# A two-layer graph kernel on eight cores: the first layer's normalisation as one ScalarE pass a tile, its shift made by GpSimd

## The chip, the cores and the metric

One Trainium2 chip, all eight cores. Each core works through two of the 16 graphs, and nothing passes between cores. The metric is the device time of the slowest core in microseconds (us). The profile names the engines PE (TensorE), PEld (its weight loads), DVE (VectorE), ACT (ScalarE), POOL (GpSimd) and SP (SyncE, which here only issues DMAs).

## The reference, cut to what matters

```python
# 16 graphs, 512 nodes, 256 features
Ah = A + eye;  dh = rsqrt(sum(Ah, -1));  An = dh[:, :, None] * Ah * dh[:, None, :]
x = layernorm(x + relu(An @ x @ kernel + bias))            # first layer: its result is called x1 here
Xw = x @ Wv + bv;  e = leaky_relu(sj[:, None, :] + si[:, :, None] + ab, 0.2)
T = A * exp(e);    T = T / (sum(T, -1) + 1e-12)
H = x @ Wk[0] + T @ x @ Wk[1] + T @ T @ x @ Wk[2] + biases
out = layernorm(x + relu(H))                               # second layer
# layernorm(x) = (x - mean) / sqrt(var + 1e-5), row by row, no gain and no offset
```

## The kernel before

Nodes are cut into NB = 4 tiles of 128 rows, so every array has an index g (graph 0 or 1 of the core) and i (tile 0 to 3). Names such as x(0,2) below mean tile 2 of graph 0. The order on each engine is written out by hand: an engine works through its list in that order and waits, at the head of each step, on semaphores that other engines raise. Nothing overtakes on an engine.

Each matrix product runs as three float32r passes (high by high, high by low, low by high). ACT writes the high part (`*_hi`), DVE or POOL the low part (`*_lo`) as source minus high part. The eight PSUM banks are handed round by a fixed table.

The part that the change touches is the end of the first layer and the start of the second:

- PE `aggregate(g, i)` fills a bank (12 matmuls). DVE `make_h0` adds the self loop `loop` (which POOL's `add_loop_bias` has given its bias, two tiles at a time, L921), DVE `make_r0` (L639) does the relu and adds the input x, from two operands in SBUF. The result is r0.
- DVE `row_stats`, `moments`, `add_eps` (L645, L649, L653) give mean and variance; POOL `root` (L927) raises to the power -0.5, two tiles in one instruction, which gives rstd.
- `norm_x1` (L663) makes x1 = (r0 - mean) * rstd. PE `turn_x1` (L311) transposes it, two matmuls a tile; ACT `high_x1t` (L456) and DVE `low_x1t` (L658) take the transposed half h = 0 or 1 (two tiles each) out of PSUM; PE `x1_w2` and `x1_w10` multiply by the second layer's weights (6 matmuls each). Both halves of graph 0 come through this before graph 1.
- ACT then takes products out of PSUM (`high_v2` L460, `take_u` L464) and makes the edge scores: `leaky` (L476), `exps` (L486), then the high part of s, `high_s` (L491). DVE does `take_score`, `low_v2`, `make_s` (L683, two SBUF operands), `low_s` (L687).
- POOL meanwhile splits the second layer's weights, `low_w2s` (L954) and `low_w10` (L949, 1024 columns), and sums bias rows, `add_bk` (L963, twice). All of these read SBUF. `add_bias` (L939) adds to what `take_u` brought.
- The second layer's own end: after the last aggregation, POOL `make_shift` makes -mean * rstd for each tile (L933) and ACT `norm_out` (L505) writes the result as scale * r1 + shift in one pass.

Of the PE's order it matters that one list serves both graphs:

```python
            aggregate(1, 2)
            x1_w2(0, 0)
            turn_x1(0, 2)
            turn_x1(0, 3)
            aggregate(1, 3)
...
            x1_w10(0, 1)
            x1_w10(0, 2)
            for i in range(NB):
                turn_x1(1, i)
            x1_w10(0, 3)
            for i in range(NB):
                x1_w2(1, i)
```

Of the kernel before, what the change touches and what calls it, by code (L numbers as in the profile page):

```python
# [24 lines left out]
ALU = mybir.AluOpType  # L25
ACT = mybir.ActivationFunctionType
# [11 lines left out]
def graph_layers(nc, x, x_t, adj_t, kern, bias, w2, w1, w0, wv_t, small, bk, out):  # L38
# [18 lines left out]
    with ExitStack() as ctx:  # L57
# [6 lines left out]
        def per_graph(make, name, *shape_dt):  # L64
            return [make(f"{name}_{g}", *shape_dt) for g in range(GRAPHS)]
# [41 lines left out]
        def per_layer(name, shape):  # L107
            return [[sb(f"{name}_{layer}_{g}", shape) for g in range(GRAPHS)] for layer in range(2)]

        stats, mean_var = per_layer("stats", [P, NB, 6]), per_layer("mean_var", [P, NB, 2])  # L110
        var_eps, rstd = per_layer("var_eps", [P, NB]), per_layer("rstd", [P, NB])
        shift = per_graph(sb, "shift", [P, NB])


        e_exp, e_leaky = sb("e_exp", [P, NB, N]), sb("e_leaky", [P, NB, N])
# [42 lines left out]
        def layer_sems(name):  # L158
# [1 line left out]

        stat_done, moment_done, eps_done, rstd_done = (
            layer_sems(n) for n in ("stat_done", "moment_done", "eps_done", "rstd_done"))
        shift_done = per_graph(sem, "shift_done")
        last_out_done = sem("last_out_done")

        def rows(i):
# [268 lines left out]
        def _(act):  # L435
# [18 lines left out]
            def high_x1t(g, h):  # L454
                act.wait_ge(turn_done[g], h + 1)
                act.activation(x1t_hi[g][:, :, columns(h)], turned(g, h), ACT.Copy).then_inc(x1t_hi_done[g], 1)  # L456
# [43 lines left out]
                act.activation(xt_hi[g][:, f, :], xt[g][:, f, :], ACT.Copy).then_inc(xt_hi_done[g], 1)  # L500

            def norm_out(g, i):
                act.wait_ge(shift_done[g], i + 1)
                act.wait_ge(r0_done[g], NB)
                act.activation(xin[g][:, i, :], r1[g][:, i, :], ACT.Identity, scale=rstd[1][g][:, i:i + 1],  # L505
                               bias=shift[g][:, i:i + 1]).then_inc(out_done[g], 1)

            def load_exp():

# [33 lines left out]
            high_w2s()  # L543
            for i in range(NB):
                high_xkd(1, i)
            for i in range(NB):
                self_loop(1, i)
            high_w10()
            high_x1t(0, 0)
            high_x1t(0, 1)  # L550
            for i in range(NB):
                high_v2(0, i)
            take_u(0, 0)
            leaky(0, 0)
            leaky(0, 1)
# [39 lines left out]
        def _(dve):  # L595
# [60 lines left out]
            def low_x1t(g, h):  # L656
                dve.wait_ge(x1t_hi_done[g], h + 1)
                dve.tensor_tensor(x1t_lo[g][:, :, columns(h)], turned(g, h), x1t_hi[g][:, :, columns(h)].bitcast(F32),  # L658
                                  ALU.subtract).then_inc(x1t_lo_done[g], 1)

            def norm_x1(g, i):
                dve.wait_ge(rstd_done[0][g], i + 1)
                dve.tensor_scalar(x1[g][:, i, :], r0[g][:, i, :], mean_var[0][g][:, i, 0:1], rstd[0][g][:, i:i + 1],  # L663
                                  ALU.subtract, ALU.mult).then_inc(x1_done[g], 1)

            def take_score(g, i):
                dve.wait_ge(xw2_done[g], i + 1)
# [110 lines left out]
            add_eps(0, 0, 0, 2)  # L778
            for i in range(NB):
                low_xkd(1, i)  # L780
            norm_x1(0, 0)
            norm_x1(0, 1)
            make_h0(0, 3)
            make_r0(0, 2)
            make_r0(0, 3)
# [4 lines left out]
            add_eps(0, 0, 2, 2)  # L790
            low_x1t(0, 0)
            make_h0(1, 0)
            norm_x1(0, 2)
            norm_x1(0, 3)
            make_h0(1, 1)
            make_r0(1, 0)
            make_r0(1, 1)
# [17 lines left out]
            add_eps(0, 1, 2, 2)  # L815
            for i in range(3):
                low_v2(0, i)
            for i in range(NB):
                norm_x1(1, i)
            make_s(0, 0)  # L820
            make_s(0, 1)
            low_v2(0, 3)
# [83 lines left out]
        @block.gpsimd  # L906
        def _(pool):
            def root_degrees(g, i):
                pool.wait_ge(const_done, 5)
                pool.wait_ge(deg1_done[g], i + 2)  # L910
                pool.tensor_tensor(dh[g][:, i:i + 2], deg1[g][:, i:i + 2], minus_half[:, 0:2], ALU.pow)\  # L911
                    .then_inc(dh_done[g], 2)

            def square_roots(g):
                pool.wait_ge(dh_done[g], NB)
                pool.tensor_tensor(dh2[g][:, :], dh[g][:, :], dh[g][:, :], ALU.mult).then_inc(dh2_done[g], 1)

# [12 lines left out]
            def make_shift(g, i):  # L930

                pool.wait_ge(rstd_done[1][g], i + 1)
                pool.tensor_scalar(shift[g][:, i:i + 1], mean_var[1][g][:, i:i + 1, 0], rstd[1][g][:, i:i + 1], -1.0,  # L933
                                   ALU.mult, ALU.mult).then_inc(shift_done[g], 1)
# [12 lines left out]
            def low_w10():
                pool.wait_ge(w10_hi_done, 1)
                pool.tensor_tensor(w10_lo[:, :, :], w10_raw, w10_hi[:, :, :].bitcast(F32), ALU.subtract)\  # L949
                    .then_inc(w10_lo_done, 1)  # L950

            def low_w2s():
                pool.wait_ge(w2s_hi_done, 1)
                pool.tensor_tensor(w2s_lo[:, :, :], w2s_raw, w2s_hi[:, :, :].bitcast(F32), ALU.subtract)\  # L954
                    .then_inc(w2s_lo_done, 1)

            def add_bk(k):

                if k == 1:
                    pool.wait_ge(ld_bk, 16)  # L960
                else:
                    pool.wait_ge(bias1_done, k - 1)
                pool.tensor_tensor(bias1[:, :], bk_rep[:, 0, :] if k == 1 else bias1[:, :], bk_rep[:, k, :], ALU.add)\  # L963
                    .then_inc(bias1_done, 1)

            def set_constants():
                pool.memset(ident[:, :], 0.0).then_inc(const_done, 1)
                pool.memset(ones[:, :], 1.0).then_inc(const_done, 1)
                pool.memset(minus_half[:, :], -0.5).then_inc(const_done, 1)
                pool.memset(ones_r[:, :].bitcast(F32), 1.0).then_inc(const_done, 1)  # L970
# [12 lines left out]
            square_roots(1)
            root(0, 0, 0, 2)
            low_w2s()
            add_loop_bias(1, 0)
            root(0, 0, 2, 2)
            add_loop_bias(1, 2)
            low_w10()
            add_bk(1)  # L990
            add_bk(2)
            root(0, 1, 0, 2)
            root(0, 1, 2, 2)
            for i in range(NB):
                add_bias(0, i)
            for i in range(3):
                add_bias(1, i)
            for i in range(NB):
                low_v1(1, i)
            root(1, 0, 0, 1)  # L1000
            add_bias(1, 3)
            make_shift(0, 0)
            root(1, 0, 1, 1)
            root(1, 0, 2, 1)
            make_shift(0, 1)
            make_shift(0, 2)
# [56 lines left out]
```

## Time and profile before

| | |
|---|---|
| time, median of 3 runs | 92.01 us (91.43 to 92.31) |
| the profiled execution's own time | 91.97 us |
| its span on the slowest core (core 7) | 90.2 us |
| spans of the eight cores | 85.0 to 90.2 us |
| busy: PE, DVE, ACT, POOL | 75.0, 68.7, 45.2, 33.8 us |
| matmuls and weight loads | 492 each |

The span runs from the first to the last instruction of a core; the time of an execution has 1.8 us more around it. All eight cores run the same program, so a stage takes the same time on each unless a transfer or PE's clock differs. A timeline row gives start, duration, engine, line, operation, output and inputs, a count, and in brackets the idle time before it with its releaser. Rows of several instructions on one line are merged, and one instruction starts a little before the one ahead of it ends, so a merged row is shorter than the sum of its parts.

### The profile page before, as it was taken

What the parts mean: (1) busy time and instruction counts of PE and PEld (TensorE: products, weight loads), DVE (VectorE), ACT (ScalarE), POOL (GpSimd) and SP (SyncE); (2) the same over time, 40 slices, a digit from 0 to 9 for tenths busy, and PEclk for the clock granted to TensorE, in tenths of its full rate; (3) what the DMA queues carried; (4) which work ended last, traced back from release to release, by engine and by line L of the source; (5) the groups of instructions that cost most, each with busy time, mean ns of one, the idle gap of its engine ahead of it and who ended that gap; (6) DMA issues with size and microseconds to landing.
All of it is one profiled execution on the core that took longest, in us unless ns stands there. A gap on an engine that the chain in (4) does not pass through costs nothing.

```text
span 90.2 us, 1540 instructions; the slowest of 8 cores (85.0 to 90.2 us)
## 1 busy us (share of the span) xinstructions
PE 75.0 (83%) x492; PEld 68.3 (76%) x492; DVE 68.7 (76%) x199; ACT 45.2 (50%) x91; POOL 33.8 (37%) x54
## 2 busy tenths in 40 slices
PE   3974934999999869719999999999999999999500
PEld 3753612999989749609988879889999999999500
DVE  2074838088349999999699965996999788999950
ACT  6032561299303882002239899999965152037150
POOL 3000002400094971994009433004170058766550
PEclk9999997557999999997599999999999999999998
DMA  0969988996972000000000000000000000000533
GB/s 1 225 148 336 197 218 133 305 200 176 330 292 116 11 0 0 0 0 0 0 0 11 0 0 0 0 0 0 7 4 0 0 4 0 7 0 0 233 116 116
DMA packets 4424, 7.18 MB, mean 80 GB/s; under 512 B 576, under 2 KB 2240, under 8 KB 4416
## 3 DMA queue, kind: packets, MB, share of 16 engines
q1 hardware_dynamic: 4416, 7.08, 28.1%
q8 instruction: 4, 0.07, 0.3%
q14 instruction: 4, 0.03, 0.1%
HBM read 6.03 MB, written 1.05 MB: 79 GB/s over the span
## 4 chain that ended last, share of the span: by engine, by line
PE 49%; DMA 15%; DVE 13%; SPq 10%; issue 5%; POOL 3%; POOLq 1%; ACT 1%; DVEq 0%; ACTq 0%
PE bank L230 16%; PE bank L232 16%; PE bank L231 15%; DMA bias<-in_bias 15%; SPq L192 6%; DVE x L663 5%; SPq L188 2%; DVE r_lo L626 1%; PE bank L311 1%; POOL r L921 1%; DVE r L639 1%; PE bank L349 1%; DVE r L633 1%; SPq L199 1%; SPq L204 1%
## 5 line engine op out<-in xcount | busy, mean ns | idle before, releaser
L230 PE MATMUL bank<-r_hi,m_hi 128*128 128x256 f32 x64 | 18.4, 287 | 0.4 <-DVE r_lo L626 0.4
L232 PE MATMUL bank<-r_hi,m_lo 128*128 128x256 f32 x64 | 18.2, 285 | 0.0
L231 PE MATMUL bank<-r_lo,m_hi 128*128 128x256 f32 x64 | 18.2, 284 | 0.0
L230 PEld LDWEIGHTS bank<-r_hi,m_hi 128*128 128x128 f32 x64 | 12.2, 191 | 0.7 <-issue 0.6
L232 PEld LDWEIGHTS bank<-r_hi,m_lo 128*128 128x128 f32 x64 | 12.3, 192 | 0.0
L231 PEld LDWEIGHTS bank<-r_lo,m_hi 128*128 128x128 f32 x64 | 12.2, 191 | 0.1
L939 POOL TENSOR_TENSOR u<-u,bias 128x256 f32<-128x256 f32 x8 | 7.1, 891 | 12.0 <-ACT u L464 11.9
L927 POOL TENSOR_TENSOR rstd<-var_eps,minus_half 128x1 f32<-128x1 f32 (+1 forms) x12 | 7.2, 599 | 11.8 <-DVE var_eps L653 11.6
L438 ACT ACTIVATE m_hi<-at 128x512 fp32r<-128x512 f32 x8 | 5.1, 632 | 8.4 <-DMA at<-in_adj_t 8.1
L612 DVE TENSOR_TENSOR m_lo<-at,m_hi 128x512 fp32r<-128x512 f32 x8 | 5.5, 690 | 4.8 <-ACT m_hi L438 4.6
L230 PE MATMUL bank<-v_hi,m_hi 128*128 128x258 f32 x32 | 9.1, 283 | 0.0
L232 PE MATMUL bank<-v_hi,m_lo 128*128 128x258 f32 x32 | 9.0, 281 | 0.0
L231 PE MATMUL bank<-v_lo,m_hi 128*128 128x256 f32 x32 | 8.9, 280 | 0.0
L505 ACT ACTIVATE xin<-r,shift,rstd 128x256 f32<-128x256 f32 x7 | 4.0, 596 | 8.6 <-POOL shift L933 8.6
L911 POOL TENSOR_TENSOR dh<-deg,minus_half 128x2 f32<-128x2 f32 x4 | 2.7, 700 | 14.8 <-DVE deg L620 14.8
L921 POOL TENSOR_TENSOR r<-r,bias 128x512 f32<-128x512 f32 x4 | 5.1, 1297 | 7.7 <-DMA bias<-in_bias 7.7
L663 DVE TENSOR_SCALAR x<-r,mean_var,rstd 128x256 f32<-128x256 f32 x8 | 7.4, 974 | 0.0
L683 DVE TENSOR_TENSOR at<-at,e_exp 128x512 f32<-128x512 f32 x8 | 5.9, 736 | 1.3 <-ACT e_exp L486 1.2
L230 PE MATMUL bank<-w_hi,t_hi 128*128 128x512 f32 x16 | 6.5, 409 | 0.0
L645 DVE BATCH_NORM_STATS2 stats<-r 128x6 f32<-128x256 f32 x16 | 6.5, 419 | 0.0
L232 PE MATMUL bank<-w_hi,t_lo 128*128 128x512 f32 x16 | 6.3, 393 | 0.0
L231 PE MATMUL bank<-w_lo,t_hi 128*128 128x512 f32 x16 | 6.2, 391 | 0.0
(97 smaller groups left out, 209.4 us busy)
## 6 DMA issues: line engine op xcount, KB each, us to landing
at<-in_adj_t SPq DMA_DIRECT2D x8, 256.0 KB, 9.3
xt<-in_x_t SPq DMA_DIRECT2D x4, 256.0 KB, 7.0
xin<-in_x SPq DMA_DIRECT2D x2, 512.0 KB, 11.8
e_leaky<-in_w SPq DMA_DIRECT2D x2, 256.0 KB, 10.5
out<-xin SPq DMA_DIRECT2D x1, 512.0 KB, 2.9
out<-xin SPq DMA_DIRECT2D x4, 128.0 KB, 1.9
bk_rep<-in_bk SPq DMA_DIRECT2D x1, 384.0 KB, 8.9
kern_raw<-in_kern SPq DMA_DIRECT2D x2, 128.0 KB, 3.7
```

The costliest lines, as they stand in the source:

```text
L192: sp.dma_start(at[g][:, j, :], adj_t[g, :, j, :]).then_inc(ld_at[g][j], 16)
L230: pe.matmul(dst[:, 0:r_hi.shape[-1]], l_hi, r_hi, start=(start and n == 0), stop=False)
L231: pe.matmul(dst[:, 0:r_lo.shape[-1]], l_hi, r_lo, start=False, stop=False)
L232: last = pe.matmul(dst[:, 0:r_hi.shape[-1]], l_lo, r_hi, start=False, stop=(stop and n == len(terms) - 1))
L438: act.activation(ah_hi[g][:, j, :], at[g][:, j, :], ACT.Copy).then_inc(ah_hi_done[g], 1)
L612: dve.tensor_tensor(ah_lo[g][:, j, :], at[g][:, j, :], ah_hi[g][:, j, :].bitcast(F32), ALU.subtract)\
L645: dve.bn_stats(stats[layer][g][:, i, :], src[:, i, :]).then_inc(stat_done[layer][g], 1)
L663: dve.tensor_scalar(x1[g][:, i, :], r0[g][:, i, :], mean_var[0][g][:, i, 0:1], rstd[0][g][:, i:i + 1], ALU.subtract, ALU.mult).then_inc(x1 ...
L683: dve.tensor_tensor(at[g][:, j, :], at[g][:, j, :], e_exp[:, j, :], ALU.mult).then_inc(s_done[g], 1)
L921: pool.tensor_tensor(loop[g][:, i:i + 2, :], loop[g][:, i:i + 2, :], bias0[:, :].unsqueeze(1).to_broadcast([P, 2, F]), ALU.add)\
L927: pool.tensor_tensor(rstd[layer][g][:, i:i + n], var_eps[layer][g][:, i:i + n], minus_half[:, 0:n], ALU.pow).then_inc(rstd_done[layer][g], n)
L939: pool.tensor_tensor(u10[g][:, i, 1, :], u10[g][:, i, 1, :], bias1[:, :], ALU.add)\
```

## The change

x1 is no longer made by DVE as (r0 - mean) * rstd with two per-row operands. POOL's `make_shift` now serves both layers and takes a layer, a graph, a first tile and a count; right behind each first-layer `root` it makes the shifts of the same two tiles. ACT makes x1 as rstd * r0 + shift, the form of `norm_out`. Eight instructions leave DVE, eight come to ACT and eight to POOL. The second layer's shifts keep their places on POOL.

```diff
+            def norm_x1(g, i):
+                act.wait_ge(shift_done[0][g], i + 1)
+                act.activation(x1[g][:, i, :], r0[g][:, i, :], ACT.Identity, scale=rstd[0][g][:, i:i + 1],
+                               bias=shift[0][g][:, i:i + 1]).then_inc(x1_done[g], 1)
@@ ACT's list
                 high_xkd(1, i)
+            norm_x1(0, 0)
+            norm_x1(0, 1)
             for i in range(NB):
                 self_loop(1, i)
             high_w10()
             high_x1t(0, 0)
+            norm_x1(0, 2)
+            norm_x1(0, 3)
             high_x1t(0, 1)
             for i in range(NB):
                 high_v2(0, i)
+            for i in range(NB):
+                norm_x1(1, i)
             take_u(0, 0)
             leaky(0, 0)
@@ DVE
-            def norm_x1(g, i):
-                dve.wait_ge(rstd_done[0][g], i + 1)
-                dve.tensor_scalar(x1[g][:, i, :], r0[g][:, i, :], mean_var[0][g][:, i, 0:1], rstd[0][g][:, i:i + 1],
-                                  ALU.subtract, ALU.mult).then_inc(x1_done[g], 1)
@@ POOL
+            def make_shift(layer, g, i, n):
+                pool.wait_ge(rstd_done[layer][g], i + n)
+                for k in range(i, i + n):
+                    pool.tensor_scalar(shift[layer][g][:, k:k + 1], mean_var[layer][g][:, k:k + 1, 0],
+                                       rstd[layer][g][:, k:k + 1], -1.0, ALU.mult, ALU.mult)\
+                        .then_inc(shift_done[layer][g], 1)
@@ POOL's list
             root(0, 0, 0, 2)
+            make_shift(0, 0, 0, 2)
             low_w2s()
             add_loop_bias(1, 0)
             root(0, 0, 2, 2)
+            make_shift(0, 0, 2, 2)
             add_loop_bias(1, 2)
             low_w10()
...
             root(0, 1, 0, 2)
+            make_shift(0, 1, 0, 2)
             root(0, 1, 2, 2)
+            make_shift(0, 1, 2, 2)
```

Where the instructions land, engine by engine. DVE, from the low part of xk of graph 1 (`r_lo`) to the relu-and-add of graph 1 (L639 before, L650 now); r_0, x_0 and t_lo are r0, x1 and the low part of transposed x1. Before:

```order
L626 SCALAR_TENSOR_TENSOR r_lo<-bank,dh,r_hi 128x256 x4
L663 TENSOR_SCALAR x_0<-r_0,mean_var_0,rstd_0 128x256 x2
L633 SCALAR_TENSOR_TENSOR r_0<-bank,dh,r_0 128x256
L639 SCALAR_TENSOR_TENSOR r_0<-r_0,xin 128x256 x2
L645 BN_STATS stats_0<-r_0 128x6 x2
L649 BN_AGGR mean_var_0<-stats_0 128x2 x2
L653 TENSOR_SCALAR var_eps_0<-mean_var_0 128x2
L658 TENSOR_TENSOR t_lo<-bank,t_hi 128x2x256
L633 SCALAR_TENSOR_TENSOR r_1<-bank,dh,r_1 128x256
L663 TENSOR_SCALAR x_0<-r_0,mean_var_0,rstd_0 128x256 x2
L633 SCALAR_TENSOR_TENSOR r_1<-bank,dh,r_1 128x256
L639 SCALAR_TENSOR_TENSOR r_1<-r_1,xin 128x256 x2
```

The same stretch of DVE now:

```order
L644 SCALAR_TENSOR_TENSOR r_0<-bank,dh,r_0 128x256
L650 SCALAR_TENSOR_TENSOR r_0<-r_0,xin 128x256 x2
L656 BN_STATS stats_0<-r_0 128x6 x2
L660 BN_AGGR mean_var_0<-stats_0 128x2 x2
L664 TENSOR_SCALAR var_eps_0<-mean_var_0 128x2
L669 TENSOR_TENSOR t_lo<-bank,t_hi 128x2x256
L644 SCALAR_TENSOR_TENSOR r_1<-bank,dh,r_1 128x256 x2
L650 SCALAR_TENSOR_TENSOR r_1<-r_1,xin 128x256 x2
```

Both pairs of L663 are gone, and the two make_r0 of graph 1 follow the low part directly. ACT, from the high part of xk of graph 1 to the first take_u, now (before, the three rows of L510 are not there):

```order
L444 ACTIVATE r_hi<-bank,dh 128x256 x4
L510 ACTIVATE x_0<-r_0,shift_0,rstd_0 128x256 x2
L451 ACTIVATE r_1<-bank,dh_1 128x256 x4
L524 ACTIVATE w_hi<-e_leaky 128x1024
L456 ACTIVATE t_hi<-bank 128x2x256
L510 ACTIVATE x_0<-r_0,shift_0,rstd_0 128x256 x2
L456 ACTIVATE t_hi<-bank 128x2x256
L460 ACTIVATE v_hi<-bank 128x256 x4
L510 ACTIVATE x_1<-r_1,shift_1,rstd_1 128x256 x4
L464 ACTIVATE u_0<-bank 128x512
```

The last four x1 tiles stand ahead of take_u(0,0) and all score work. POOL, from the first root to the weights' low part, now (before, without the L934 rows):

```order
L927 TENSOR_TENSOR rstd_0<-var_eps_0,minus_half 128x2
L934 TENSOR_SCALAR shift_0<-mean_var_0,rstd_0 128x1 x2
L956 TENSOR_TENSOR w2s_lo<-e_exp,w2s_hi 128x516
L921 TENSOR_TENSOR r_1<-r_1,bias 128x512
L927 TENSOR_TENSOR rstd_0<-var_eps_0,minus_half 128x2
L934 TENSOR_SCALAR shift_0<-mean_var_0,rstd_0 128x1 x2
L921 TENSOR_TENSOR r_1<-r_1,bias 128x512
L951 TENSOR_TENSOR w_lo<-e_leaky,w_hi 128x1024
```

Each pair of shifts stands ahead of a long POOL instruction that was there before.

## Rows read from the trace of the kernel before

**Rows 1.** The page's chain that ended last, core 7, by line.

```profile
PE bank L230 16%; PE bank L232 16%; PE bank L231 15%; DMA bias<-in_bias 15%; SPq L192 6%; DVE x L663 5%; SPq L188 2%; DVE r_lo L626 1%; PE bank L311 1%; POOL r L921 1%; DVE r L639 1%; PE bank L349 1%; DVE r L633 1%; SPq L199 1%; SPq L204 1%
```

**Rows 2.** Span and mean granted PE clock of two cores.

```profile
core 1: 90.1 us, clock 0.931
core 7: 90.2 us, clock 0.940
```

**Rows 3.** Waits of core 1 from 27.5 us: total us, times, longest.

```profile
PE bank L311 <- DVE x L663: 3.3, 3, 1.9
```

**Rows 4.** Timeline of core 1, DVE.

```profile
32.50 1.88 DVE L663 TENSOR_SCALAR x<-r,mean_var,rstd 128x256 f32<-128x256 f32 x2
...
37.49 3.69 DVE L663 TENSOR_SCALAR x<-r,mean_var,rstd 128x256 f32<-128x256 f32 x2
...
41.50 1.43 DVE L639 SCALAR_TENSOR_TENSOR r<-r,xin 128x256 f32<-128x256 f32 x2
...
46.88 0.25 DVE L653 TENSOR_SCALAR var_eps<-mean_var 128x2 f32<-128x2 f32 x2
...
48.03 1.80 DVE L663 TENSOR_SCALAR x<-r,mean_var,rstd 128x256 f32<-128x256 f32 x4
```

**Rows 5.** Timeline of core 1, POOL.

```profile
31.65 1.29 POOL L954 TENSOR_TENSOR w2s_lo<-e_exp,w2s_hi 128x516 fp32r<-128x516 f32 x1
...
37.40 1.28 POOL L921 TENSOR_TENSOR r<-r,bias 128x512 f32<-128x512 f32 x1
38.64 2.39 POOL L949 TENSOR_TENSOR w_lo<-e_leaky,w_hi 128x1024 fp32r<-128x1024 f32 x1
...
41.84 0.80 POOL L963 TENSOR_TENSOR bias<-bias,bk_rep 128x256 f32<-128x256 f32 x1
47.19 1.36 POOL L927 TENSOR_TENSOR rstd<-var_eps,minus_half 128x2 f32<-128x2 f32 x2 [4.54 <-DVE var_eps L653]
```

**Rows 6.** Busy time by stretch, core 1: stretch, length, PE, PEld, DVE, ACT, POOL, clock, DMA.

```profile
38.30:41.30 3.00, 0.63 (x4) 0.21 (x4) 3.00 (x3) 0.00 (x0) 3.00 (x3) 1.00 0.00 0
41.80:45.20 3.40, 3.38 (x28) 3.17 (x27) 3.40 (x12) 0.64 (x2) 0.80 (x1) 1.00 0.02 5
...
52.60:84.60 32.00, 31.99 (x244) 30.75 (x244) 28.23 (x85) 19.42 (x41) 13.11 (x20) 1.00 0.03 11
```

**Rows 7.** Timeline of core 1, PE: x1_w2(0,2) and x1_w2(1,0) begin.

```profile
43.91 0.39 PE L230 MATMUL bank<-w2s_hi,t_hi 128*128 128x258 f32 x1
...
52.56 0.39 PE L230 MATMUL bank<-w2s_hi,t_hi 128*128 128x258 f32 x1
```

**Rows 8.** Timeline of core 1, ACT.

```profile
31.89 1.62 ACT L451 ACTIVATE r<-bank,dh 128x256 f32<-128x256 f32 x4 [0.27 <-DVE r_lo L626]
33.41 1.05 ACT L519 ACTIVATE w_hi<-e_leaky 128x1024 fp32r<-128x1024 f32 x1
...
45.13 1.25 ACT L460 ACTIVATE v_hi<-bank 128x256 fp32r<-128x256 f32 x4 [2.76 <-DVE score L668]
47.05 0.60 ACT L464 ACTIVATE u<-bank 128x512 f32<-128x512 f32 x1 [0.66 <-PE bank L232]
...
50.68 1.09 ACT L456 ACTIVATE t_hi<-bank 128x512 fp32r<-128x512 f32 x2 [0.35 <-PE bank L311]
```

**Rows 9.** Timeline of core 7, ACT and POOL: two norm_out, two make_shift.

```profile
81.05 1.09 ACT L505 ACTIVATE xin<-r,shift,rstd 128x256 f32<-128x256 f32 x2 [1.51 <-POOL shift L933]
...
84.95 0.50 POOL L933 TENSOR_SCALAR shift<-mean_var,rstd 128x1 f32<-128x1 f32 x2
```

**Rows 10.** The same view of core 7.

```profile
41.90:45.30 3.40, 3.40 (x18) 3.40 (x18) 2.59 (x11) 0.70 (x3) 0.00 (x0) 0.50 0.00 0
```

**Rows 11.** Timeline of core 7, POOL.

```profile
30.72 1.31 POOL L954 TENSOR_TENSOR w2s_lo<-e_exp,w2s_hi 128x516 fp32r<-128x516 f32 x1
```

**Rows 12.** The same view of core 5, in the loading phase.

```profile
8.10:11.50 3.40, 0.02 (x1) 0.00 (x0) 0.22 (x1) 0.88 (x2) 0.00 (x0) 1.00 0.97 310
11.50:14.90 3.40, 2.78 (x7) 2.24 (x8) 3.01 (x5) 2.50 (x5) 0.00 (x0) 0.50 1.05 369
```

More of the change, by code:

```diff
@@ L111, in graph_layers @@
         var_eps, rstd = per_layer("var_eps", [P, NB]), per_layer("rstd", [P, NB])
-        shift = per_graph(sb, "shift", [P, NB])
+        shift = per_layer("shift", [P, NB])
         e_exp, e_leaky = sb("e_exp", [P, NB, N]), sb("e_leaky", [P, NB, N])
@@ L162, in graph_layers @@
             layer_sems(n) for n in ("stat_done", "moment_done", "eps_done", "rstd_done"))
-        shift_done = per_graph(sem, "shift_done")
+        shift_done = layer_sems("shift_done")
         last_out_done = sem("last_out_done")
@@ L502, in norm_out @@
             def norm_out(g, i):
-                act.wait_ge(shift_done[g], i + 1)
+                act.wait_ge(shift_done[1][g], i + 1)
                 act.wait_ge(r0_done[g], NB)
                 act.activation(xin[g][:, i, :], r1[g][:, i, :], ACT.Identity, scale=rstd[1][g][:, i:i + 1],
-                               bias=shift[g][:, i:i + 1]).then_inc(out_done[g], 1)
+                               bias=shift[1][g][:, i:i + 1]).then_inc(out_done[g], 1)
+            def norm_x1(g, i):
+                act.wait_ge(shift_done[0][g], i + 1)
+                act.activation(x1[g][:, i, :], r0[g][:, i, :], ACT.Identity, scale=rstd[0][g][:, i:i + 1],
+                               bias=shift[0][g][:, i:i + 1]).then_inc(x1_done[g], 1)
             def load_exp():
@@ L780, in _ @@
                 low_xkd(1, i)
-            norm_x1(0, 0)
-            norm_x1(0, 1)
             make_h0(0, 3)
@@ L792, in _ @@
             make_h0(1, 0)
-            norm_x1(0, 2)
-            norm_x1(0, 3)
             make_h0(1, 1)
@@ L817, in _ @@
                 low_v2(0, i)
-            for i in range(NB):
-                norm_x1(1, i)
             make_s(0, 0)
@@ L928, in root @@
                                    ALU.pow).then_inc(rstd_done[layer][g], n)
[L930 to L934, printed above, removed]
+            def make_shift(layer, g, i, n):
[4 more added lines that the diff above has]
+                        .then_inc(shift_done[layer][g], 1)
             def add_bias(g, i):
@@ L1001, in _ @@
             add_bias(1, 3)
-            make_shift(0, 0)
+            make_shift(1, 0, 0, 1)
             root(1, 0, 1, 1)
             root(1, 0, 2, 1)
-            make_shift(0, 1)
-            make_shift(0, 2)
+            make_shift(1, 0, 1, 1)
+            make_shift(1, 0, 2, 1)
             root(1, 0, 3, 1)
-            make_shift(0, 3)
+            make_shift(1, 0, 3, 1)
             root(1, 1, 0, 1)
             root(1, 1, 1, 1)
-            make_shift(1, 0)
-            make_shift(1, 1)
+            make_shift(1, 1, 0, 1)
+            make_shift(1, 1, 1, 1)
             root(1, 1, 2, 1)
-            make_shift(1, 2)
+            make_shift(1, 1, 2, 1)
             root(1, 1, 3, 1)
```

## The prediction

> **What bounds the kernel now.** I read the page's chain first. Half of it is PE's three matmul lines, but one line of another engine stands out: L663, the instruction that the change removes, with 5% [rows 1]. Then the spans: cores 1 and 7 are the slowest, within 0.1 us [rows 2]. I work on core 1, because its clock was full through the stretch in question, and come back to core 7 for what the clock costs. Its waits say where L663 hurts: PE waited 3.3 us in three places for x1, longest 1.9 [rows 3].
>
> The timeline shows why. Alone, an x1 tile takes DVE about 0.45 us: the four of graph 1 took 1.80 [rows 4]. The pair x(0,2), x(0,3) took 3.69. POOL's L921 ran until 37.40 + 1.28 = 38.68 and its L949 until 38.64 + 2.39 = 41.03 [rows 5], and the DVE pair ended at 37.49 + 3.69 = 41.18. So each DVE tile ended only after the long POOL instruction beside it. The first pair did the same beside L954 (1.88 us). And it happened to another DVE line: the two make_r0 at 41.50 took 1.43 us and ended at 42.93, 0.3 after L963's end at 42.64. That row decides this prediction, since make_r0 stays on DVE.
>
> The Trainium skill ("SBUF — State Buffer", Who interferes with whom) states that DVE and GpSimd share one pair of ports exclusively, that DVE takes it in a two-port mode and also with two SBUF inputs while GpSimd reads SBUF, and that ScalarE waits for nobody. The rows agree for both kinds, 3.69 us and 1.43 us. By this rule the x1 pass is free on ACT and make_r0 is not; if only the L663 form collided, the sum would be that of rival 2 below.
>
> Behind this stage PE is full: 31.99 of 32.00 us from 52.60 to 84.60 [rows 6]. What x1_w2(1,0), at 52.56 [rows 7], gains or loses is kept to the end. ACT is as tight: in its timeline no row from 50.68 to 66.5 has idle time ahead of it, save the 0.35 us at 50.68 itself [rows 8].
>
> **The change part by part (core 1).** Prices: two shifts 0.50 us on POOL (0.24 for each further one); two x1 passes 1.09 on ACT, of which each holds the next back by 0.49 [rows 9]. These are the same forms on the same shapes.
>
> *x(0,0), x(0,1).* POOL's shifts start where L954 started, 31.65, so they are there at 31.9 and 32.1. ACT runs the passes from 31.95 to 33.03; DVE ended its pair at 34.38. PE no longer waits and gains 1.0 us here. ACT's self_loop (31.89) and high_w10 (33.41) move back by 1.04 [rows 8], so high_x1t(0,0) can start at 35.4 and DVE's low part is ready at 36.7. PE gets to x1_w2(0,0) about 0.9 earlier than before.
>
> *Statistics of tiles 2 and 3.* DVE goes on at 32.50 without L663. make_r0(0,2) meets L954, now 32.1 to 33.4, and ends at 33.7; make_r0(0,3) slips in at 33.6, before POOL's next L921, which waits for self_loop(1,1) until 33.8. add_eps starts at 35.0, POOL's root at 35.3, the shifts at 36.0, ACT's passes run from 36.3 to 37.4. PE transposes at 37.5 (before, DVE's pair ended at 41.18), and aggregate(1,3) starts 3.6 us earlier. Read no further, the change is worth over 3 us.
>
> *Where that goes.* POOL's L921 now starts at 36.46 and L949 at 37.7, ending at 40.1. DVE: low_x1t(0,0) to 36.7, two make_h0 (one operand in PSUM, not held up), then make_r0(1,0) at 37.4, held until L921's end (done 38.0), and make_r0(1,1) at 37.9, held for the whole of L949: it ends at 40.4. The long stall isn't removed. It moves from x(0,3) to make_r0(1,1), 0.95 us earlier because POOL is earlier. low_x1t(0,1) stands behind it, so x1_w2(0,2) starts at 41.35 in place of 43.91 [rows 7], after a PE wait of 1.2. From here to add_eps of graph 1 DVE does what it did, all of it earlier by 42.93 - 40.38 = 2.55: add_eps at 44.33 in place of 46.88 [rows 4].
>
> *x(1,0) to x(1,3).* Before: root pair at 47.19, 0.3 behind add_eps, and DVE's four passes beside ACT's take_u(0,0) at 47.05. Now POOL: root 44.64, shifts 45.29 and 45.53, root 45.77 (a root is 0.67 of the pair's 1.36 in [rows 5]), shifts 46.42 and 46.66. ACT has finished high_v2 by 44.0 (46.38 less 2.55), and PE has the product for take_u ready at 44.4. But ACT's list has the x1 passes first: it stands idle until 45.59, passes at 45.59, 46.08, 46.72 and 47.21, and **take_u(0,0) starts at 47.70, not 47.05**. Queued behind it are two leaky, exps, take_u, exps: with it 3.15 us of ACT work without a wait. high_x1t(1,0) starts at 50.85, before 50.68. The second exps ends at 50.98 in place of 50.33, so make_s(0,1) on DVE ends some 0.2 later than it did, then low_v2(0,3), then low_x1t(1,0), done at 52.75. **x1_w2(1,0) starts at 52.8 against 52.56: 0.25 us later.** All 2.55 us are gone into ACT's list. Ends for this term: -0.2 if a pass holds ACT by 0.38 (the pace of the PSUM copies, 33.41 - 31.89 over four [rows 8]) in place of 0.49, since 4 x 0.11 is 0.45; +0.75 if the shifts of this path cost twice what rows 9 show. I take +0.25, from the row of the same form.
>
> *What it does to PE's clock.* From x1_w2(0,2) to the end of x1_w10(0,3) PE has 8.4 us of work: 43.91 to 52.56 less a short wait [rows 7]. Starting at 41.35 it is through at 49.75, and has nothing until 52.8: **3.0 us without a matmul**. Before, the emptiest stretch was 38.3 to 41.3, with 0.63 of 3.0 us busy [rows 6]. Behind that stretch the clock of core 7 fell to half, 0.50 for 3.4 us [rows 10], and core 5's too; core 1's didn't (1.00, [rows 6]). In the loading phase core 5 had one matmul in 3.4 us and ran the next 3.4 at 0.50 [rows 12]. The new gap is emptier than the one that took two cores of eight, so I expect it to take most. Price: at half clock 18 matmuls went in 3.4 us, at full clock 28 [rows 6, 10]; 10 matmuls at 0.12 are 1.2 us. Core 7 as a whole: it was 0.93 ahead of core 1 at L954 (30.72 in [rows 11], 31.65 in [rows 5]) and ended 0.1 behind it, so it lost 1.0. I take 1.1. It now falls where PE is full, so nothing hides it. Its ends are 0, the clock that core 1 kept, and 1.2.
>
> *Cover.* The 0.66 us of ACT idle before take_u(0,0) [rows 8] were the room for these passes, and that isn't enough. DVE is rid of eight instructions, but past 50 us it isn't what PE waits for.
>
> **Sum.** Core 1: 90.1 + 0.25 + 1.1 = 91.45. Around the span lie 91.97 - 90.2 = 1.8, which gives 93.2. The execution's own 91.97 stands at the runs' median 92.01, so there is no further correction. Core 7 loses its old fall and takes the new one: 90.2 - 1.0 + 1.35 = 90.6, below core 1.
>
> **The rivals.**
> 1. *The clock stays up on the slowest core*: 90.1 + 0.25 + 1.8 = 92.2, no change. For it: core 1 kept its clock through the old gap.
> 2. *Faster: make_r0(1,1) isn't held by L949.* DVE reaches it before POOL starts L949, or slips in between two POOL instructions. Then add_eps comes at 43.1, take_u(0,0) at 46.45, x1_w2(1,0) at 51.5, a gain of 1.0 to 1.1: 90.9 if the clock also holds, 92.0 if not. It decides at L949's start: DVE must be 0.25 us earlier. Against it: L921 stands right ahead of L949 and holds make_r0(1,0) as well, so a later POOL makes DVE later too; and both L639 of [rows 4] were held. Here I also count a shorter ACT list than I reckon.
> 3. *Slower still: POOL's L921 gets ahead of make_r0(0,3)*, at 33.8 against my 33.6. Then the statistics come 1.1 later, L949 ends at 41.25, and everything to x1_w2(1,0) moves by 1.15: 94.3.
> 4. *The stall was the cost and goes*, the plain reading of rows 1 and 3: 3.3 us of waits less, 88.7. It needs room in ACT's list, and [rows 8] show that there is none behind 50.68; I give it no chance beyond rival 2's.
>
> **How the numbers follow.** Forecast (stall moves, ACT late, clock falls on the slowest core) 0.50; rival 1 0.22; rival 2 0.18; rival 3 0.10. A measurement of this kernel tells about 1%, 0.9 us, from no change: 91.1 and 92.9 are the bounds. Of the forecast's 0.50 I put 0.08 under 92.9 (a fall that partly lies in the gap itself costs less); rival 1 is no change; of rival 2 0.15 is faster. Faster 0.15, same 0.33, slower 0.52. The range goes from rival 2 at 90.9 to 94.2, between the forecast's upper end (90.1 + 1.0 + 1.2 + 1.8 = 94.1) and rival 3.
>
> **What the profile after would show.** Right: no L663; the second make_r0 of graph 1 over 2 us long and ending with POOL's 1024-column instruction; ACT idle before x(1,0), waiting for POOL's shift; take_u(0,0) 16.7 us behind the start of POOL's first rstd (before 47.05 - 31.00 = 16.05); PE idle about 3 us ahead of x1_w2(1,0), and half clock behind that on several cores. Wrong: make_r0(1,1) at 0.4 us, take_u(0,0) over 0.5 earlier than before, or PE's gap under 2 us. What would overturn the sum without any of these: transfers that land otherwise, since cores 1 and 7 are last through their loading phase.

## The result and the profile after

| | time, us | ratio to before, 95% interval |
|---|---|---|
| before, 16 runs | 91.92 median (90.98 to 93.04) | 1 |
| changed, 16 runs | 92.84 median (91.79 to 94.19) | 1.0117 [1.0077, 1.0157] |
| changed, profiled execution | 92.62, span 90.8 | |

The change makes the kernel 1.2% slower, and the interval leaves out 1. Medians are over all executions and ratios only over those that the chip ran in its faster state, so the two need not divide out. The forecast was 93.2 us, 1.2 us above before; measured are 0.9 us between the medians, 1.1 us by the ratio. The median of 92.84 us stands just under the 92.9 that the prediction had set as the bound of "no change". The page of the changed kernel, core 1: busy time of each engine, the clock row, the chain by line:

```profile
PE 74.9 (82%) x492; PEld 68.3 (75%) x492; DVE 64.6 (71%) x191; ACT 49.3 (54%) x99; POOL 36.5 (40%) x62
...
PEclk9999975999999999999999555999999999999975
...
DMA xin<-in_x 15%; PE bank L230 13%; PE bank L232 12%; PE bank L231 12%; DVE r L650 5%; SPq L192 5%; SPq L188 3%; POOL rstd L927 2%; ACT r L451 2%; DVE r_lo L637 1%; DVE r L644 1%; DVE t_lo L669 1%; ACT e_exp L486 1%; DVE stats L656 1%; POOL shift L934 1%
```

L663's 5% of [rows 1] are gone, and another DVE line, L650, has 5% in its place: make_r0. The clock row shows 555 in the middle. The waits of core 1 from 27 us:

```profile
DVE at L689 <- ACT e_exp L486: 5.2, 3, 4.7
PE bank L230 <- DVE t_lo L669: 4.8, 3, 3.1
...
ACT x L510 <- POOL shift L934: 3.1, 4, 1.9
```

PE waits nowhere for x1 any more (3.3 us in [rows 3]). It waits 4.8 us for t_lo, 3.1 of them in one place, and ACT waits for POOL's shifts.

Cores enter this stage at different times (POOL's first first-layer root between 25.9 and 31.0 us before, 25.7 and 29.3 after), so from here times are **counted from that root**: it starts at 27.96 on core 1 after, at 31.00 before. Timeline of core 1, POOL:

```profile
27.96 0.69 POOL L927 TENSOR_TENSOR rstd<-var_eps,minus_half 128x2 f32<-128x2 f32 x1
28.74 0.50 POOL L934 TENSOR_SCALAR shift<-mean_var,rstd 128x1 f32<-128x1 f32 x2
29.20 1.30 POOL L956 TENSOR_TENSOR w2s_lo<-e_exp,w2s_hi 128x516 fp32r<-128x516 f32 x1
...
33.75 1.28 POOL L921 TENSOR_TENSOR r<-r,bias 128x512 f32<-128x512 f32 x1
35.00 2.61 POOL L951 TENSOR_TENSOR w_lo<-e_leaky,w_hi 128x1024 fp32r<-128x1024 f32 x1
...
42.15 0.70 POOL L927 TENSOR_TENSOR rstd<-var_eps,minus_half 128x2 f32<-128x2 f32 x1 [2.86 <-DVE var_eps L664]
42.96 0.50 POOL L934 TENSOR_SCALAR shift<-mean_var,rstd 128x1 f32<-128x1 f32 x2
```

And DVE of the same core:

```profile
34.45 3.44 DVE L650 SCALAR_TENSOR_TENSOR r<-r,xin 128x256 f32<-128x256 f32 x2
...
38.15 0.67 DVE L669 TENSOR_TENSOR t_lo<-bank,t_hi 128x512 fp32r<-128x512 f32 x1
...
41.84 0.25 DVE L664 TENSOR_SCALAR var_eps<-mean_var 128x2 f32<-128x2 f32 x2
...
49.92 1.27 DVE L669 TENSOR_TENSOR t_lo<-bank,t_hi 128x512 fp32r<-128x512 f32 x2
```

The pair L650 is make_r0(1,0) and (1,1). Taken singly they are 0.87 and 2.65 us long; the last end of the pair, 34.45 + 3.44 = 37.89, is 0.3 behind the end of L951 (35.00 + 2.61 = 37.61). This is the pattern of L663 in [rows 4, 5], on another instruction. The low part behind it, L669 at 38.15, is what x1_w2(0,2) waited for. ACT of the same core:

```profile
40.09 1.26 ACT L460 ACTIVATE v_hi<-bank 128x256 fp32r<-128x256 f32 x4 [4.21 <-DVE score L674]
43.26 1.09 ACT L510 ACTIVATE x<-r,shift,rstd 128x256 f32<-128x256 f32 x2 [1.90 <-POOL shift L934]
44.51 1.09 ACT L510 ACTIVATE x<-r,shift,rstd 128x256 f32<-128x256 f32 x2 [0.16 <-POOL shift L934]
45.51 0.57 ACT L464 ACTIVATE u<-bank 128x512 f32<-128x512 f32 x1
...
48.65 1.09 ACT L456 ACTIVATE t_hi<-bank 128x512 fp32r<-128x512 f32 x2
```

ACT stands idle 1.90 us ahead of x(1,0), and take_u(0,0) (L464) starts at 17.55, against 16.05 in [rows 8]. PE of the same core, the last matmul of x1_w10(0,3) and the first of x1_w2(1,0):

```profile
47.15 0.40 PE L232 MATMUL bank<-w_hi,t_lo 128*128 128x512 f32 x1
50.65 0.58 PE L230 MATMUL bank<-w2s_hi,t_hi 128*128 128x258 f32 x1 [3.10 <-DVE t_lo L669]
```

So x1_w2(1,0) starts at 22.69 against 21.56 before. Then the clock. Busy time by stretch of core 1 (columns as in [rows 6]), the gap and what follows it:

```profile
47.30:50.60 3.30, 0.25 (x2) 0.00 (x0) 2.50 (x5) 3.30 (x7) 0.72 (x1) 0.88 0.00 0
50.70:54.10 3.40, 3.40 (x16) 3.40 (x17) 1.41 (x4) 3.27 (x8) 1.89 (x2) 0.50 0.00 0
```

The same view of core 3, which kept its clock behind the same gap:

```profile
48.60:51.90 3.30, 0.29 (x2) 0.00 (x0) 2.46 (x5) 3.30 (x7) 0.72 (x1) 1.00 0.00 0
52.00:55.40 3.40, 3.40 (x26) 3.35 (x27) 1.80 (x7) 3.40 (x10) 1.49 (x2) 1.00 0.00 0
```

16 matmuls against 26 in 3.4 us: at the lower level (0.50, which is 1.2 GHz, of 2.4) PE does 10 fewer. From the root to the end of the core's span (span less root):

| kernel, profiled execution | cores with full clock behind the gap | cores that fell to half |
|---|---|---|
| before | 59.1 (0 to 4), 59.3 (6) | 60.07, 60.08 (5, 7; old gap) |
| changed | 60.1 to 60.3 (0, 3, 4, 5) | 61.8, 61.5, 61.8 (2, 6, 7); 62.9 (1, half for 6.8 us) |

### The profile page after: what moved, and what is told of

It reads as the page before. It is cut to its first block, busy times and chain, and to the rows that moved or that the text cites. A ratio compares the mean times of both kernels' runs of the same rounds, so it can differ in the third digit from the quotient of the medians.

```text
span 90.8 us, 1548 instructions; the slowest of 8 cores (87.2 to 90.8 us)
## 1 busy us (share of the span) xinstructions
PE 74.9 (82%) x492; PEld 68.3 (75%) x492; DVE 64.6 (71%) x191; ACT 49.3 (54%) x99; POOL 36.5 (40%) x62
## 4 chain that ended last, share of the span: by engine, by line
PE 38%; DMA 15%; DVE 15%; SPq 10%; ACT 8%; issue 5%; POOL 4%; POOLq 1%; DVEq 0%; ACTq 0%
DMA xin<-in_x 15%; PE bank L230 13%; PE bank L232 12%; PE bank L231 12%; DVE r L650 5%; SPq L192 5%; SPq L188 3%; POOL rstd L927 2%; ACT r L451 2%; DVE r_lo L637 1%; DVE r L644 1%; DVE t_lo L669 1%; ACT e_exp L486 1%; DVE stats L656 1%; POOL shift L934 1%
## 5 line engine op out<-in xcount | busy, mean ns | idle before, releaser
L941 POOL TENSOR_TENSOR u<-u,bias 128x256 f32<-128x256 f32 x8 | 7.6, 946 | 15.5 <-ACT u L464 15.5
L230 PE MATMUL bank<-w2s_hi,t_hi 128*128 128x258 f32 x16 | 6.0, 374 | 4.8 <-DVE t_lo L669 4.8
L230 PEld LDWEIGHTS bank<-w2s_hi,t_hi 128*128 128x128 f32 x16 | 4.1, 258 | 5.6 <-DVE t_lo L669 5.6
L921 POOL TENSOR_TENSOR r<-r,bias 128x512 f32<-128x512 f32 x4 | 5.1, 1291 | 5.1 <-DMA bias<-in_bias 4.6
L650 DVE SCALAR_TENSOR_TENSOR r<-r,xin 128x256 f32<-128x256 f32 x8 | 6.2, 818 | 0.4 <-DMA xin<-in_x 0.4
```

Of the source, the lines that this page charges most:

```text
L230: pe.matmul(dst[:, 0:r_hi.shape[-1]], l_hi, r_hi, start=(start and n == 0), stop=False)
L650: dve.scalar_tensor_tensor(r0[g][:, i, :], r0[g][:, i, :], 0.0, xin[g][:, i, :], ALU.max, ALU.add)\
```

## The experiments

The theory, as predicted: (a) DVE's make_r0(1,1) is held by POOL's low_w10, (b) ACT's list, with the x1 passes of graph 1 ahead of take_u(0,0), spends what DVE gained and more, (c) PE's gap ahead of x1_w2(1,0) brings half clock on several cores. The rivals, in turn: something other than L951 holds make_r0; ACT's list is no bound; the clock isn't worth anything.

**Graph 1's x1 on DVE again** (parts a and b apart)

```diff
@@ ACT's list
-            for i in range(NB):
-                norm_x1(1, i)
@@ DVE, behind low_v2(0, 2)
+            for i in range(NB):
+                norm_x1(1, i)
@@ POOL
-            make_shift(0, 1, 0, 2)
-            make_shift(0, 1, 2, 2)
```

> The changed kernel with graph 1's four x1 passes back on DVE (at their old place), their four shifts off POOL; graph 0's stay on ACT. All times here are counted from the start of POOL's first rstd of the first layer, where x1_w2(1,0) started at 21.6 us before and at 22.7 after, and take_u(0,0) at 16.05 and 17.55. Theory (the four passes at the head of ACT's score work ate the gain): take_u(0,0) starts when PE has its product, at about 14.2, x1_w2(1,0) at 19.3 to 19.8, time 0.975 to 0.985 of the kernel before. Rival (the loss is DVE's, from the stall of make_r0(1,1)): that stall stays at 2.6 us here, so x1_w2(1,0) stays within 0.5 us of 22.7 and the time at 1.005 or more.

Measured: 89.09 us, ratio 0.9746 [0.9645, 0.9847]. POOL's root and ACT, core 1:

```profile
26.18 0.69 POOL L932 TENSOR_TENSOR rstd<-var_eps,minus_half 128x2 f32<-128x2 f32 x1
```

```profile
38.32 1.25 ACT L460 ACTIVATE v_hi<-bank 128x256 fp32r<-128x256 f32 x4 [4.21 <-DVE score L677]
40.21 0.60 ACT L464 ACTIVATE u<-bank 128x512 f32<-128x512 f32 x1 [0.63 <-PE bank L232]
...
43.84 1.09 ACT L456 ACTIVATE t_hi<-bank 128x512 fp32r<-128x512 f32 x2 [0.35 <-PE bank L311]
```

take_u(0,0) starts at 14.03, as soon as PE's product is there; before it was 16.05. x1_w2(1,0) starts at 19.58 (before 21.56), every core ends at 57.1 to 57.6, and no core falls to half in this part. make_r0(1,1) is still held for 2.65 us, and the kernel is 2.5% faster than before all the same. So (b) is shown: the 2 us that the first four passes win are real, and the four passes of graph 1 with their shifts turn them into a loss. This run takes the passes off ACT and the shifts off POOL together; the run with the scores first, below, leaves both where they are and changes ACT's order alone.

**POOL's low_w10 cut to 16 of its 1024 columns**

```diff
-                pool.tensor_tensor(w10_lo[:, :, :], w10_raw, w10_hi[:, :, :].bitcast(F32), ALU.subtract)\
+                pool.tensor_tensor(w10_lo[:, :, 0:8], w10_raw[:, :, 0:8], w10_hi[:, :, 0:8].bitcast(F32), ALU.subtract)\
@@ POOL, early
+            pool.memset(w10_lo[:, :, :].bitcast(F32), 0.0)
```

> The changed kernel, but POOL's low_w10 makes 16 of its 1024 columns (the rest of that low part is set to zero at the start, so the low part of those weights is left out of the result). Theory (make_r0(1,1) is held by low_w10, and through it low_x1t(0,1), x1_w2(0,2) and add_eps of graph 1): make_r0(1,1) takes 0.4 to 0.7 us in place of 2.64, add_eps of graph 1 comes 1.5 to 2 us earlier than the 13.9 of the changed kernel, take_u(0,0) and x1_w2(1,0) follow by about as much (x1_w2(1,0) at 20.7 to 21.2), time 0.98 to 0.995 of the kernel before. Rival (DVE's stall is hidden and ACT alone sets the end): x1_w2(1,0) stays at 22.7 and the time at 1.01.

Measured: 92.8 us (median of 12; the ratio rests on three of them), ratio 0.9969 [0.9882, 1.0057]. DVE, then ACT, of core 1 (root 28.31):

```profile
34.80 1.23 DVE L650 SCALAR_TENSOR_TENSOR r<-r,xin 128x256 f32<-128x256 f32 x2
...
40.34 0.24 DVE L664 TENSOR_SCALAR var_eps<-mean_var 128x2 f32<-128x2 f32 x2
```

```profile
41.75 1.10 ACT L510 ACTIVATE x<-r,shift,rstd 128x256 f32<-128x256 f32 x2 [1.90 <-POOL shift L934]
...
44.00 0.57 ACT L464 ACTIVATE u<-bank 128x512 f32<-128x512 f32 x1
```

(a) is shown: with L951 at 0.41 us the second make_r0 is 0.43 us long, not 2.65, and add_eps(1) comes at 12.03, not 13.88. All that follows moves with it by the same 1.9, to x1_w2(1,0) at 20.82. ACT still stands idle 1.90 us for the shifts. The cores that kept their clock (1 and 3) end at 58.3, 1.9 before the changed kernel's 60.2 and 0.8 before the 59.1 of before. But the other six fell to half clock behind the gap and end at 59.8 to 61.1. The ratio came out above the expected 0.98 to 0.995 and can't be told from 1. That the fall takes what the shorter hold gives is read from these ends, not from the time.

**Twelve matmuls in PE's gap** (part c alone)

```diff
@@ PE, behind x1_w10(0, 3)
+            pe.wait_ge(u_taken[0], 1)
+            for n in range(12):
+                pe.matmul(bank[V2_BANKS[1][1]][:, :], warm_up[:, 0:P], warm_up[:, :], start=True, stop=True)
```

> The changed kernel with 12 more matmuls of 512 columns of zeros on PE, between x1_w10(0,3) and x1_w2(1,0), into a bank that is free then: 2.8 us of the 3.5 us in which PE has nothing. Theory (the gap makes the clock fall to half on about half of the cores, and that costs 1.3 to 2.7 us there): no core shows half clock between 17 and 30 us after POOL's first rstd, x1_w2(1,0) stays at 22.7, and the time goes from 1.012 to about 1.003 of the kernel before. Rival (the fall is not what the slowest core pays): clocks higher, time still 1.010 to 1.015.

Measured: 92.6 us, ratio 1.0059 [0.9982, 1.0136]. Busy time by stretch, core 3:

```profile
49.40:52.70 3.30, 3.00 (x14) 2.12 (x12) 2.53 (x5) 3.30 (x7) 0.74 (x1) 1.00 0.00 0
52.80:56.20 3.40, 3.40 (x27) 3.31 (x28) 1.83 (x7) 3.40 (x10) 1.48 (x2) 1.00 0.00 0
```

No core fell (a granted clock of 1.00 on all eight through this part). x1_w2(1,0) stays at 22.7 and all cores end at 60.2 to 60.6, in place of 61.5 to 62.9 on those that had fallen. The interval overlaps that of the changed kernel, so the time alone doesn't settle it. Both kernels once more, on one chip:

> The changed kernel once more, so that it shares its chip and its runs of the kernel before with e8_fill_gap_again. Both theories: 1.008 to 1.016 of the kernel before, x1_w2(1,0) at 22.7, half clock behind it on about half of the cores.

> The kernel of e3_fill_gap once more, beside the changed kernel itself. Theory (the fall of the clock behind PE's gap is part of what the slowest core pays): no half clock between 17 and 30 us after POOL's first rstd, time 0.5 to 1% under that of e7_change_again. Rival (the slowest core is set by its loading phase, and a fall elsewhere is covered): within 0.3% of e7_change_again.

Measured: changed kernel 93.89 us, 1.0206 [1.0144, 1.0268]; with the gap filled 92.18 us, 1.0041 [1.0000, 1.0081]. The intervals are apart. Of the changed kernel seven of eight cores fell this time. Core 0:

```profile
52.80:56.10 3.30, 3.30 (x17) 3.30 (x16) 1.08 (x4) 2.66 (x7) 1.10 (x2) 0.50 0.00 0
```

Core 6, the one that kept its clock:

```profile
52.70:56.10 3.40, 3.40 (x27) 3.31 (x28) 1.77 (x7) 3.40 (x10) 1.48 (x2) 1.00 0.00 0
```

With the gap filled no core fell. Its core 0 behind the gap:

```profile
53.30:56.70 3.40, 3.40 (x26) 3.32 (x27) 1.77 (x7) 3.40 (x10) 1.49 (x2) 1.00 0.00 0
```

In the changed kernel the seven end at 61.7 to 61.9, core 6 at 60.27: 1.5 us for a fall. With the gap filled all end at 60.1 to 60.6, and the time is 1.7 us shorter (93.89 - 92.18). (c) is shown, with its price. Both sizes went beyond what was expected: 1.0206 for the changed kernel in place of 1.008 to 1.016, and a difference of 1.8% in place of 0.5 to 1%.

**take_u(0,0) and the two leaky ahead of the x1 passes, all on ACT**

```diff
@@ ACT's list
-            for i in range(NB):
-                norm_x1(1, i)
             take_u(0, 0)
             leaky(0, 0)
             leaky(0, 1)
+            for i in range(NB):
+                norm_x1(1, i)
```

> The changed kernel with ACT's list in another order: take_u(0,0), leaky(0,0), leaky(0,1) ahead of the four x1 passes of graph 1. Theory (ACT stood idle, waiting for POOL's shift, with take_u ready behind): take_u(0,0) at about 14.2, passes from 15.7 to 17.8, x1_w2(1,0) at 20.7 to 21.2, time 0.985 to 0.995 of the kernel before. Rival (ACT's list is too long in any order): x1_w2(1,0) at 22.2 or later, time at 1.01.

Measured: 91.13 us, ratio 0.9929 [0.9886, 0.9973]. ACT, core 1 (root 29.53):

```profile
43.56 0.60 ACT L464 ACTIVATE u<-bank 128x512 f32<-128x512 f32 x1 [0.63 <-PE bank L232]
...
45.19 2.08 ACT L510 ACTIVATE x<-r,shift,rstd 128x256 f32<-128x256 f32 x4
...
48.67 1.09 ACT L456 ACTIVATE t_hi<-bank 128x512 fp32r<-128x512 f32 x2
```

take_u(0,0) starts at 14.03 and fills the idle time; the passes start at 15.66, only 0.36 later than in the changed kernel, and high_x1t(1,0) comes at 19.14 against 20.69. x1_w2(1,0) starts at 21.16 (0.4 before the old 21.56), PE's last gap is 1.4 us, core 7 ends at 59.3 and the others at 58.6 to 58.7. The order of ACT's list alone turns 1.2% slower into 0.7% faster. It does not reach DVE's 19.58: the four passes still hold ACT for 2.08 us, now ahead of the exps.

**Only graph 1's x1 on ACT** (the part that costs, alone)

```diff
@@ ACT's list
-            norm_x1(0, 0)
-            norm_x1(0, 1)
...
-            norm_x1(0, 2)
-            norm_x1(0, 3)
@@ DVE, in their old places
+            norm_x1(0, 0)
+            norm_x1(0, 1)
...
+            norm_x1(0, 2)
+            norm_x1(0, 3)
@@ POOL
-            make_shift(0, 0, 0, 2)
-            make_shift(0, 0, 2, 2)
```

> The kernel before with graph 1's half of the change alone: four shifts on POOL and four x1 passes on ACT ahead of take_u(0,0); graph 0's passes stay on DVE. Theory (graph 1's half costs about 3 us, graph 0's half gives 2): add_eps of graph 1 at 15.9 us after POOL's first rstd as before, take_u(0,0) at 19.5 (16.05 before), x1_w2(1,0) at 24.7 (21.56 before), time 1.03 to 1.045 of the kernel before. Rival (the halves don't add; the loss is mostly graph 0's): 1.00 to 1.02.

Measured: 98.29 us, ratio 1.0687 [1.0617, 1.0757]. ACT, core 1 (root 28.68):

```profile
46.07 1.09 ACT L510 ACTIVATE x<-r,shift,rstd 128x256 f32<-128x256 f32 x2 [1.90 <-POOL shift L939]
...
48.33 0.57 ACT L464 ACTIVATE u<-bank 128x512 f32<-128x512 f32 x1
```

take_u(0,0) starts at 19.65, 3.6 behind before, x1_w2(1,0) at 24.79, and cores that kept their clock end at 62.3, 3.2 behind before. Its size went beyond the expectation of 1.03 to 1.045: here both PE gaps are open, the old one at x(0,3) and the new one. Cores 2 and 5 fell behind both and ended at 65.97 and 64.62; core 3 fell behind the old one alone (63.5), core 4 behind the new one alone (63.9). 3.2 us come from the lists, up to 3.7 from the clock.

**The low part ahead of the held make_r0** (on top of graph 1's x1 on DVE)

```diff
@@ DVE, ahead of make_r0(1, 0)
+            low_x1t(0, 1)
@@ DVE, behind row_stats(0, 1, 0)
-            low_x1t(0, 1)
```

> The kernel of e1_graph1_on_dve (0.975 of the kernel before, x1_w2(0,2) at 10.93 and x1_w2(1,0) at 19.57 us after POOL's first rstd), with DVE's low_x1t(0,1) moved ahead of the two make_r0 of graph 1, the second of which is held 2.2 us by POOL's low_w10. Theory (PE waits for low_x1t(0,1) only because it stands behind the held make_r0): x1_w2(0,2) at 9.3, add_eps of graph 1 unchanged or 0.3 earlier, PE then meets the x1 tiles of graph 1 at its transposes, x1_w2(1,0) at 18.8 to 19.2, time 0.965 to 0.972. Rival (another wait follows at once, such as scores or make_h0): x1_w2(1,0) stays at 19.57, time 0.975.

Measured: 89.42 us, ratio 0.9721 [0.9669, 0.9773]. DVE, core 1 (root 29.03):

```profile
36.99 0.69 DVE L667 TENSOR_TENSOR t_lo<-bank,t_hi 128x512 fp32r<-128x512 f32 x1 [1.38 <-ACT t_hi L456]
...
44.17 2.32 DVE L672 TENSOR_SCALAR x<-r,mean_var,rstd 128x256 f32<-128x256 f32 x4
```

x1_w2(0,2) starts 1.65 us earlier, at 9.28, and nothing comes of it: x(1,0) starts at 15.14, x1_w2(1,0) at 19.65 (19.58 without the edit), and the cores end at 57.1 to 57.8. PE now reaches its transposes before the last x1 tile is there: the four took 2.32 us, against 1.81 without the edit, since now two of them, not one, are held by POOL's `add_bias` (0.84 and 0.92 us in place of 0.41). The rival's step held: another wait follows at once. The time doesn't tell the two apart, since its interval holds both 0.972 and 0.975.

**Two more orders on top**

```diff
@@ PE, ahead of the turn_x1(1, i)
+            x1_w10(0, 3)
@@ DVE
+            low_v2(0, 3)
+            low_x1t(1, 0)
+            low_x1t(1, 1)
             make_s(0, 1)
```

> The kernel of e5_low_half_first with two more orders changed: PE's x1_w10(0,3) ahead of the transposes of graph 1, and DVE's low_v2(0,3) and low_x1t(1,0), (1,1) ahead of make_s(0,1). Theory (in e5 PE waited for the x1 tiles of graph 1 and then for low_x1t(1,0), which stood behind make_s(0,1)): x1_w2(1,0) at 18.6 to 19.0 us after POOL's first rstd in place of 19.65, time 0.6 to 1% under that of e1_graph1_on_dve. Rival (ACT's score work sets the pace by then and takes it back later): x1_w2(1,0) earlier, last instruction no earlier than 57.0 after the first rstd, time within 0.4% of e1.

Measured: 89.53 us, ratio 0.9805 [0.9655, 0.9954]. The last matmul of x1_w10(0,3) starts at 17.5, the transposes run from 17.8 to 18.8, x1_w2(1,0) starts at 19.77 and the cores end at 57.2 to 58.0: no better, and not even the earlier x1_w2(1,0) that I forecast. PE (core 1) waited for the low part, whose x1 tiles DVE has only then:

```profile
43.36 1.04 PE L311 MATMUL bank<-ident,x 128*128 128x128 f32 x8
45.37 0.39 PE L230 MATMUL bank<-w2s_hi,t_hi 128*128 128x258 f32 x1 [0.98 <-DVE t_lo L667]
```

Both orders leave the x1 tiles of graph 1 where they are. The plain version once more, on the same chip:

> The kernel of e1_graph1_on_dve once more, as the reference of e9_two_orders on the same chip. Both theories: 0.97 to 0.98 of the kernel before, x1_w2(1,0) at 19.6, no half clock past the loading phase.

Measured: 89.59 us, ratio 0.9795 [0.9692, 0.9898], all cores at 57.0 to 57.1. This kernel, graph 0's x1 on ACT and graph 1's on DVE, is 2 to 2.5% faster than before. The two variants on top of it (0.972 and 0.981) can't be told from it; it is the simplest of the three.

## Why the forecast held, and where its working missed

Slower, and by about 1%, came as forecast. Step by step, core 1, us from the root:

| step | before | forecast | after |
|---|---|---|---|
| make_r0(0,3) starts ahead of POOL's L921 (rival 3) | | 2.6 / 2.8 | 2.75 / 3.06 |
| make_r0(1,1) ends | 11.93 | 9.38 | 9.93 |
| x1_w2(0,2) | 12.91 | 10.35 | 10.91 |
| add_eps of graph 1 | 15.88 | 13.33 | 13.88 |
| x(1,0) | 17.03 | 14.59 | 15.30 |
| take_u(0,0) | 16.05 | 16.70 | 17.55 |
| high_x1t(1,0) | 19.68 | 19.85 | 20.69 |
| x1_w2(1,0) | 21.56 | 21.80 | 22.69 |

*The stall moves to make_r0(1,1)*: right. It was held until 0.3 behind L951's end, and the run with the short L951 shows that it was this instruction. The Trainium skill ("SBUF — State Buffer", Who interferes with whom) states that a DVE instruction with two SBUF inputs contends with a GpSimd instruction that reads SBUF. These runs agree: 2.65 us beside the L951 of 2.61 us, 0.43 us with L951 cut to 0.41. Rival 2 (make_r0 not held) is out, and so is rival 4 (the stall goes). One reading was off without harm to the sum: the four x1 tiles of graph 1 in [rows 4] weren't alone. One of them, at 48.67, took 0.84 us beside POOL's L939; alone a tile takes 0.41, not 0.45.

*DVE's gain is spent in ACT's list*: right, and shown by the run with graph 1's x1 on DVE (-2.0 us) and by that with the scores first (-1.5).

**The term of +0.25 us for ACT's list is the step that missed: it measured +1.13**, on PE's x1_w2(1,0), and +1.1 on the ends of cores with full clock (60.2 against 59.1). The 0.88 between them, from the table: 0.55 is there at add_eps already (L951 started at 7.04 in place of 6.70 = 37.7 - 31.0, and took 2.61 us in place of 2.39), 0.16 lies between add_eps and x(1,0), 0.14 between x(1,0) and take_u(0,0), and 0.04 behind it. Some 0.5 of this is one price. I had put the first shift 0.65 behind the start of its root, the pace of two independent roots [rows 5]. It waits for the rstd that its own engine has just written, and started at 0.78 (28.74 - 27.96); the instruction behind the pair came at 1.24 (29.20), not 1.13. So each root with its pair holds POOL for 0.11 to 0.13 longer than reckoned. Two stand ahead of L951, the third ahead of x(1,0), where the start of the shift counts (0.16), the fourth ahead of x(1,2). POOL stands idle between the first pair and L951; the first delay gets there through DVE, whose make_r0(0,2) is held until behind L956's end. The other large part is L951's own 0.22, for which I had no row, since before an x1 tile, not a make_r0, stood at its start. Another 0.1 lies between add_eps and the root of tiles 2 and 3 (0.4 us where I had 0.3); the rest I can't place. My upper end for this term, +0.75, was too low as well.

*PE's gap brings half clock on the slowest core*: right in kind, on four of eight cores and on seven in the other execution. The gap was 3.5 us between starts, 3.10 of them a wait, for my 3.0. The price was 1.3 to 1.6 us where I took 1.1 (upper end 1.2), and 2.7 on core 1, which stayed at half for 6.8 us.

*The sum* therefore came out closer than its terms deserve. Core 1 took 62.87 from root to end, and I had 60.43 (59.08 + 0.25 + 1.1). In the profiled execution it entered the stage 3.0 us earlier than in that of before (27.96 against 31.00), for which the change has no part: it is the loading phase. The times differ by 0.9 to 1.1 us, which is no more than a core with full clock (1.1) and less than a fallen one (2.4 and more) would say. That 1.2 us were forecast and about 1 measured is in part luck. What remains of it I can only argue: before, cores fell as well (5 and 7, +1.0), so the kernel before pays part of this too. The runs with the filled gap fit that: 1.0 to 1.5 us later on every core than before's unfallen ones, and only 0.4 to 0.6% slower in the time.

*Rival 1 (clock stays up on the slowest core, 92.2)* is the state that the filled gap made, at 92.6 and 92.18 us. That its number fits is luck as well: it was summed with 0.25 for the lists, where 1.1 was measured. *Rival 3* didn't happen: make_r0(0,3) was 0.3 ahead of L921.

## What to carry to other kernels

Before moving work to an engine that has the lower busy share (before, 45.2 us of ACT against 68.7 of DVE), look at what stands behind the new place in its list, and whether its input is there when the list gets to it: here four passes waited 1.9 us for their input with ready work behind them. Moving the half that had room, and leaving the other, gave 2 to 2.5%; moving both lost 1.2 to 2.1%. And when DVE is held by a long GpSimd instruction, taking away the held instruction hands the hold to the next one of that kind, so look along DVE's list as far as the long instruction reaches.

## What the runs showed of the hardware

- A GpSimd instruction that waits for the result of the one just ahead of it starts about 0.1 us after that one's end: 0.78 us behind the start of an instruction of 0.69 us, against 0.65 for an independent one. Two shifts are 0.50 together.
- The long GpSimd instruction's own length goes with what DVE has at its start. L951 took 2.60 to 2.62 us on every core with a DVE make_r0 there (after, and with graph 1 on DVE), 2.39 to 2.46 with an x1 tile there (before, and with only graph 1's x1 on ACT), and 2.41 to 2.44 in the two runs with the low part moved ahead, where make_r0 came up only in its middle. That make_r0 lengthens it is argued from this, not shown. The make_r0 at its start was itself let in between two long GpSimd instructions that stand back to back (34.45 + 0.87 = 35.32, L921 until 35.03, L951 from 35.00).
- Two BN_STATS, with one SBUF input, weren't held beside L921 (0.74 us for the two at 31.04, L921 from 31.02 to 32.32; 0.74 at 40.85 with POOL idle).
- A held instruction ends a fixed time behind the GpSimd one: 0.3 us for make_r0 (37.89 against 37.61), 0.15 us for the x1 tile (41.18 against 41.03).
- Whether a core falls to half clock behind a given gap isn't decided by the gap alone: the same 3.3 us with one or two matmuls in it took four cores in one execution and seven in another. With twelve matmuls on zeros in it no core fell, in two executions.
